# Moving the preparation of quantised weights from the first attention stage to the mixture stage, with loads, reciprocals and first-pass matmuls reordered

**Trace summary.** The page is one execution under the profiler, slowest core; times in us unless marked ns, Lnnn a source line. Parts: engine busy times, 40 slices in busy tenths (PEclk is TensorE's granted clock), DMA queues, the critical chain, the costliest instruction groups (busy, mean ns, idle before and its releaser), DMA issues. The chain is left out here.

```text
span 1344.7 us, 19980 instructions
## 1 busy us (share of the span) xinstructions
PE 1108.7 (82%) x6391; PEld 823.2 (61%) x6398; DVE 822.9 (61%) x1590; ACT 581.4 (43%) x878; POOL 398.1 (30%) x509
## 2 busy tenths in 40 slices
PE   2379867778682799999999956999999999998576
PEld 1145544444451477777777844888888878887254
DVE  1466554454461566555455445777787778777787
ACT  5056533433443344232232234544454445444575
POOL 5122465465423000000000002433343344342562
PEclk9999978877897799999999977999999999999899
DMA  6813323323333121000000021000000000000001
GB/s 201 259 50 110 103 68 106 97 68 113 90 85 99 60 82 59 1 0 0 0 0 1 0 77 49 5 5 9 4 4 8 4 4 4 4 0 0 5 25 35
DMA packets 47646, 63.68 MB, mean 47 GB/s; under 512 B 9472, under 2 KB 37040, under 8 KB 47040
## 3 DMA queue, kind: packets, MB, share of 16 engines
q1 hardware_dynamic: 46864, 62.75, 16.0%
q10 hardware_dynamic: 720, 0.14, 0.1%
HBM read 43.41 MB, written 21.82 MB: 49 GB/s over the span
## 5 line engine op out<-in xcount | busy, mean ns | idle before, releaser
L423 DVE TENSOR_REDUCE a_mx<-a_p 128x2 f32<-128x512 f32 x256 | 165.9, 686 | 111.8 <-PE a_p L306 111.5
L511 ACT ACTIVATE a_probs<-a_p 128x1024 f32<-128x1024 f32 x128 | 123.8, 1020 | 171.7 <-PE a_p L325 171.7
L1699 POOL TENSOR_SCALAR c_ms<-c_ssq 128x4 f32<-128x4 f32 x80 | 16.3, 204 | 588.0 <-DVE c_ssq L1450 588.0
L306 PE MATMUL a_p<-a_kst,a_qst 128*128 128x512 f32 x256 | 119.6, 527 | 69.6 <-DVE a_mx L423 51.7
L1108 ACT ACTIVATE m_sg<-m_g 128x512 f32<-128x512 f32 x68 | 40.7, 598 | 195.2 <-PE m_g L816 195.2
L1007 DVE TENSOR_TENSOR m_sg<-m_sg,m_u 128x512 f32<-128x512 f32 x68 | 46.8, 688 | 127.6 <-PE m_u L816 119.4
L306 PEld LDWEIGHTS a_p<-a_kst,a_qst 128*128 128x128 f32 x256 | 51.4, 219 | 114.1 <-DVE a_mx L423 95.5
L325 PE MATMUL a_p<-a_qst,a_kst 128*128 128x256 f32 x512 | 86.2, 316 | 26.4 <-ACT a_qst L504 24.1
L325 PEld LDWEIGHTS a_p<-a_qst,a_kst 128*128 128x128 f32 x512 | 75.7, 215 | 50.1 <-ACT a_qst L504 33.3
L1291 PE MATMUL c_pj<-c_w_hi,c_in_hi 128*128 128x512 f32 x192 | 84.9, 442 | 10.4 <-DVE c_w_lo L1433 7.1
L1596 ACT ACTIVATE c_sq<-c_pj 128x512 f32<-128x512 f32 x80 | 47.8, 597 | 98.6 <-PE c_pj L1293 98.6
(11 more groups left out here) (251 smaller groups left out, 2772.2 us busy)
## 6 DMA issues: line engine op xcount, KB each, us to landing
a_qk_scratch<-a_split SPq DMA_DIRECT2D x16, 768.0 KB, 3.4
stage<-in_mix_w_dram SPq DMA_DIRECT2D x17, 384.0 KB, 3.1
a_qst<-a_qk_scratch SPq DMA_DIRECT2D x16, 384.0 KB
a_kst<-a_qk_scratch SPq DMA_DIRECT2D x64, 96.0 KB
stage<-in_att_w_dram SPq DMA_DIRECT2D x10, 512.0 KB, 4.0
a_pv_scratch<-a_pvs SPq DMA_DIRECT2D x16, 256.0 KB, 3.2
a_bit_f<-in_bit_w_dram SPq DMA_DIRECT2D x2, 1024.0 KB, 15.3
a_rep_scratch<-a_inv_scratch SPq DMA_DIRECT2D x16, 128.0 KB, 2.5
```

The lines of the kernel that those rows point to most:

```text
L306: nc.tensor.matmul(p1[pair][:], qst[n % 3][:, g, tc * P:(tc + 1) * P], kst[n % 3][:, g, 2 * pair:2 * pair + 2, :], start=True, stop=True). ...
L423: nc.vector.tensor_reduce(mx[:, tc, head:head + 2], p1[pair][:].rearrange("p (h s) -> p h s", h=2), AX.X, ALU.max).then_inc(s["mx_done"], 1)
L511: nc.scalar.activation(probs[tile % 4][:].rearrange("p k c t -> p (k c t)"), p2[tile % 2][:], ACT.Exp).then_inc(s["exp_done"], 1)
```

**Timings so far.**

| | before |
|---|---|
| median of three runs | 1347.74 us |
| profiled execution: its own time, span | 1346.53 us, 1344.7 us |
| busy in the span: PE, DVE, ACT, POOL | 1108.7, 822.9, 581.4, 398.1 us |
| 85 to 115 us: PE, DVE, ACT, POOL busy in 30 us | 26.79, 22.33, 17.57, 10.18 us, granted clock 1.00 |
| 295 to 325 us: PE, DVE, ACT, POOL busy in 30 us | 22.51, 16.15, 12.23, 18.76 us, granted clock 0.78 |

**Computes.**

```python
x = x + tanh(g_xattn[0]) * L0_xattn(layernorm(x), ctx, mask, mask, ...)   # 16 heads of 8, softmax over 256 x 256
x = x + tanh(g_ffn[0])   * L0_ffn(layernorm(x), ...)                      # 8 experts, top 2, and a shared expert
x = x + tanh(g_xattn[1]) * L1_xattn(layernorm(x), ctx, ...)               # 16 query heads, 4 kv heads of 128
x = x + tanh(g_ffn[1])   * L1_ffn(layernorm(x), w_gate, w_up, w_down)     # quantised activations and weights

def _weight_quant(w):                      # used by L1_ffn on each of its three weights
    scale = 1.0 / jnp.clip(jnp.mean(jnp.abs(w)), EPS)
    q = jnp.round(jnp.clip(w * scale, -1.0, 1.0)) / scale
    return w + jax.lax.stop_gradient(q - w)
```

**Modification.** The load, summing and rounding of the three weights of the last stage move out of the first attention. In the mixture they are done one weight in each of groups 1 to 3: ScalarE sums at chunk 5, TensorE spreads the sum at chunk 12, VectorE rounds in three operations at chunks 13 to 15; all three weights pass through one tile. Loops over groups 1 and 2 become plain code, group by group. In the first attention the loads come in six groups of batches in place of four, and the constants in the order of their use. The first pass of batch 0 goes through the larger PSUM tiles, in eight pieces. In each step the four first-pass matmuls of a quarter are placed before, between and after the two second-pass tiles. The reciprocals of a batch are taken and used a step later, and GpSimd and the DMA queue do their parts in another order. The core of the diff:

```diff
-    bit_f = [shared["stage"][:, 0:2 * FF]] + [sb(f"a_bit_f{i}", [P, 2 * FF])[:] for i in (1, 2)]
-    bit_sum = sb("a_bit_sum", [P, 3])
-    ones = sb("a_ones", [P, P])
-    bit_scale = sb("a_bit_scale", [P, 3])
...
-    LOADS = ((0, 1), (1, 4), (4, 8), (8, 16))
+    load_in = [sem(f"load_in{i}") for i in range(6)]
+    LOADS = ((0, 1), (1, 2), (2, 4), (4, 8), (8, 12), (12, 16))
     group_of = [i for i, (a, z) in enumerate(LOADS) for _ in range(a, z)]
     KQ_DMAS = 7
-    PASS1 = 4, 5, 5, 2
...
+            load_group(0)
             sp.dma_start(mask_in, mask.rearrange("b o t -> (b o) t")).then_inc(s["mrow_in"], 16)
-            for dst, src in ((w_sb[:, 2, :], wv), (bv_row[:].unsqueeze(1), bv.partition_broadcast(P)),
-                             (mask_col[:], shared["mask_col_dram"]), (ident[:], shared["ident_dram"]),
-                             (gates[:].unsqueeze(1), shared["gates_dram"].partition_broadcast(P)),
-                             (gate_mask[:], mask_c)):
-                sp.dma_start(dst, src).then_inc(s["consts_in"], 16)
-            wait(sp, s["zero_done"], 5)
+            load_group(1)
...
             sp.dma_start(qm_dram.ap()[:, 0:HEADS0, :],
                          mask_rows[:, 3:4, :].broadcast_to([B, HEADS0, D]).bitcast(F32)).then_inc(s["mstore_in"], 16)
-            load_x(1)
-            load_ctx(1)
-            load_mask(1)
+            sp.dma_start(ident[:], shared["ident_dram"]).then_inc(s["consts_in"], 16)
             store_qk(0)
             load_qk(0)
+            for dst, src in ((w_sb[:, 2, :], wv), (bv_row[:].unsqueeze(1), bv.partition_broadcast(P)),
+                             (mask_col[:], shared["mask_col_dram"])):
+                sp.dma_start(dst, src).then_inc(s["consts_in"], 16)
             store_qk(1)
-            load_x(2)
-            load_ctx(2)
-            load_mask(2)
+            load_group(2)
             load_qk(1)
+            for dst, src in ((gates[:].unsqueeze(1), shared["gates_dram"].partition_broadcast(P)), (gate_mask[:], mask_c)):
+                sp.dma_start(dst, src).then_inc(s["gates_in"], 16)
+            load_group(3)
             store_qk(2)
-            load_x(3)
-            load_ctx(3)
-            load_mask(3)
             load_qk(2)
-            for i in range(3):
-                sp.dma_start(bit_f[i], shared["bit_dram"][i]).then_inc(s["bit_in"], 16)
-            for b in range(B + 2):
+            load_group(4)
+            load_group(5)
+            for b in range(B + 3):
                 if 0 < b and b + 2 < B:
                     store_qk(b + 2)
-                if b >= 2:
+                if 1 <= b <= B:
+                    store_pv(b - 1)
+                if 0 < b and b + 2 < B:
+                    load_qk(b + 2)
+                if 1 <= b <= B:
+                    move_sums(b - 1)
+                if 2 <= b <= B + 1:
                     store_inverse(b - 2)
                 if 1 <= b <= B:
-                    store_pv(b - 1)
-                if b >= 2:
+                    load_sums(b - 1)
+                if 2 <= b <= B + 1:
                     repeat_inverse(b - 2)
-                if 0 < b and b + 2 < B:
-                    load_qk(b + 2)
-                if b >= 2:
                     load_inverse(b - 2)
-                if 1 <= b <= B:
-                    move_sums(b - 1)
-                    load_sums(b - 1)
-            wait(sp, s["bit_chain"], 2 + 9)
...
-                tc, g, pair = i // (2 * GROUPS), i // 2 % GROUPS, i % 2
+                tc, g, pair = i // (2 * GROUPS), i // 2 % GROUPS, 1 - i % 2
...
+            def first_pass1(tile):
+                tc, g = tile // GROUPS, tile % GROUPS
+                if tile == 0:
+                    wait(pe, s["kq_in"], 16 * KQ_DMAS)
+                wait(pe, s["mx_done"], 2 * (tile - 1))
+                for pair in range(2):
+                    last = nc.tensor.matmul(p2[tile % 2][:, pair * 512:(pair + 1) * 512], qst[0][:, g, tc * P:(tc + 1) * P],
+                                            kst[0][:, g, 2 * pair:2 * pair + 2, :], start=True, stop=True)
+                last.then_inc(s["p1_ready"], 2)
...
             project_qk(0)
             project_qk(1)
-            project_qk(2)
-            wait(pe, s["consts_in"], 16 * 6)
+            for tile in range(8):
+                first_pass1(tile)
+                if tile == 3:
+                    project_qk(2)
+            pe.wait_ge(s["consts_in"], 16 * 4)
+            transpose_max(0)
             project_v(0)
-            for i in range(16):
-                pass1(0, i)
-            transpose_max(0)
             for b in range(B):
                 n = b + 1
-                done = 0
+                more = n < B
                 for j in range(GH):
-                    count = PASS1[j] if n < B else 0
+                    if more:
+                        pass1(n, 4 * j)
                     pass2(b, 2 * j)
+                    if more:
+                        pass1(n, 4 * j + 1)
                     pass2(b, 2 * j + 1)
-                    for k in range(count):
-                        pass1(n, done)
-                        done += 1
-                        if k == 1 and j == 0:
-                            project_v(n)
-                        if k == 1 and j == 2 and b + 3 < B:
-                            project_qk(b + 3)
-                    if j == 0 and b == 2:
-                        bit_means()
+                    if more:
+                        pass1(n, 4 * j + 2)
+                    if more and j == 0:
+                        project_v(n)
+                    if j == 2 and b + 3 < B:
+                        project_qk(b + 3)
+                    if more:
+                        pass1(n, 4 * j + 3)
                     if j > 0:
                         weigh(b, j - 1)
-                if n < B:
+                if more:
                     transpose_max(n)
                 weigh(b, 3)
...
+            def first_reduce_max(tile):
+                tc, g = tile // GROUPS, tile % GROUPS
+                dve.wait_ge(s["p1_ready"], 2 * tile + 2)
+                nc.vector.tensor_reduce(mx[:, tc, GH * g:GH * g + GH], p2[tile % 2][:].rearrange("p (h s) -> p h s", h=GH),
+                                        AX.X, ALU.max).then_inc(s["mx_done"], 2)
...
             row_statistics(1)
             normalise(1)
             full_qk(1)
-            normalise(2)
-            full_qk(2)
-            dve.wait_ge(s["consts_in"], 16 * 6)
+            for tile in range(8):
+                first_reduce_max(tile)
+                if tile == 2:
+                    row_statistics(2)
+                    normalise(2)
+                if tile == 4:
+                    full_qk(2)
             value_bias(0)
-            dve.wait_ge(s["gate_done"], 1)
-            nc.vector.tensor_scalar(gate_mask[:].rearrange("p b t -> p (b t)"), gate_mask[:].rearrange("p b t -> p (b t)"),
-                                    gates[:, 0:1], None, ALU.mult).then_inc(s["set_done"], 1)
-            for i in range(16):
-                reduce_max(0, i)
-            row_statistics(2)
-            dve.wait_ge(s["set_done"], 5)
             for b in range(B):
                 n = b + 1
-                done = 0
                 for j in range(GH):
-                    count = PASS1[j] if n < B else 0
-                    for k in range(count):
-                        reduce_max(n, done)
-                        done += 1
-                        if k == 1 and j == 0:
+                    for i in range(4 * j, 4 * j + 4):
+                        if n < B:
+                            reduce_max(n, i)
+                        if i == 2 and n < B:
                             value_bias(n)
-                    if j == 0 and b == 2:
-                        bit_scales()
+                        if i == 5 and b >= 2:
+                            inverse(b - 2)
+                        if i == 5 and b == 1:
+                            dve.wait_ge(s["gate_done"], 1)
+                            nc.vector.tensor_scalar(gate_mask[:].rearrange("p b t -> p (b t)"),
+                                                    gate_mask[:].rearrange("p b t -> p (b t)"),
+                                                    gates[:, 0:1], None, ALU.mult).then_inc(s["set_done"], 1)
+                            dve.wait_ge(s["set_done"], 4)
+                        if i == 5 and b in (0, 3, 6):
+                            row_statistics(3 + b // 3)
                 if b + 3 < B:
                     full_qk(b + 3)
-                if b == 0:
-                    row_statistics(3)
-                if b >= 1:
-                    inverse(b - 1)
-                if b >= 2:
-                    statistics_after(b - 2)
-            inverse(B - 1)
-            statistics_after(B - 2)
-            statistics_after(B - 1)
+                if b >= 3:
+                    statistics_after(b - 3)
+            for b in range(B - 2, B):
+                inverse(b)
```

(149 more changed lines are left out.)

107 lines of the change are left out of this document (50 added, 57 removed).

**Predicted.** The prediction took the slowest ring of engines to set each first-attention step. It summed 60 + 34 + 9 - 3 = 100 us, for 1246 us; tail and unrolled loops made it 1244 us, range 1228 to 1262 us.

**Outcome.** New time over old: 0.9056, so faster.

The changed kernel took 1220.24 us (median of four runs, 1218.47 to 1223.2) against 1347.95 us; the ratio is 0.9056, with a 95% interval of 0.9034 to 0.9077.

The account below looks back on a forecast made before the run.

Parts of the forecast that it names:

- The roundings: First attention: without the 7.1 us GpSimd roundings, nine steps fall from 24.7 to about 18 us, saving 60 us.
- The spread: First attention: first-pass matmuls between second pass and weighing let TensorE work during VectorE's maxima; 0.6 us in 15 steps, 9 us.
- The start: Before the first shift: without waiting for quantised weights and ScalarE's sums, it comes at 38 us, some 34 us earlier.
- The mixture: Mixture: nine roundings cost 13 to 25 us, nearly all in VectorE's gaps; 3 us charged, mostly at chunk 12.
- The way to slower: First attention: roundings only hide DMA round trips, first-pass matmuls wait for reloads, fifteen steps take 25 us; about 1361 us, chance 0.03.

**Why the prediction was too cautious.**

The direction was right: 128 us were saved, 104 forecast, and the time fell below the range. (The terms of the forecast add up to 100 us; its 1246 us follow from the 1346.53 us of the profiled run, and with the median of 1347.74 us they would be 1248.) The main cause of the measured gain, and of the miss, is the step of the first attention: fifteen steps shrank by 100.5 us in all, to 15.03 us each in the plain case, and 69 us had been counted for them. The reordering of matmuls, loads, reciprocals and of GpSimd's work does it: with the preparation of the weights put back and only the reordering kept, the kernel took 1248.59 us, 98 us less than before, and the fifteen steps took 230.1 us, as in the changed kernel (230.0).

- **The roundings, forecast 60 us.** The claim was that nine roundings of 7.1 us on GpSimd lengthen nine steps from 18 to 24.7 us, as they hold up the residue of the next queries and keys. For the kernel before this was right: with only the preparation of the weights moved, the kernel took 1260.44 us, with steps of 17.3 to 18.8 us, 63 us less over the fifteen. But what made them cost their full length was not seen. GpSimd waited in twelve steps, 10.1 to 12.3 us in each, for reciprocals that a DMA queue loaded behind GpSimd's own residue of that step, and made the next residue only then. This is a ring with no slack: GpSimd's residue, its store by the queue, the queue's list up to the reciprocals, and GpSimd again. The changed kernel lets GpSimd use the reciprocals a step later. Nine operations of the same length added to it cost 0.7 us; with GpSimd's old order restored they cost 62 us. So moving the roundings out and opening the ring are not two gains to be added: either one removes the 60 us.
- **The spread, forecast 9 us.** This is the step that failed. The change places the first-pass matmuls before, between and after the second-pass tiles. It was argued that TensorE was busy for 26.79 of 30 us, so that at most a tenth of a step was to be had, and 0.6 us was counted in each of 15 steps. On top of the move, the reordering took 37 us off the fifteen steps (267.1 to 230.0 us), 2.5 us each. Two things were wrong. The busy share is no bound: the changed kernel does the same matmuls in a step of 15.03 us where TensorE had shown 16.13 us of busy time in one of 17.77 us. And the step had two limits of nearly the same length: the ring over GpSimd and the DMA queue (17.5 us on average with the matmuls spread and the ring closed), and the grouped order on TensorE (18.0 us in a plain step with the ring open). With the preparation moved and only the matmuls spread, the kernel took 1259.16 us, its steps 5 us less in all; with only the matmuls grouped again in the changed kernel, it took 1276.55 us. Neither part alone gives much; together they take the step from 17.8 to 15.3 us on average. The prediction priced the spread by itself and did not count the new order of GpSimd at all; with GpSimd's old order alone restored, the changed kernel took 1297.63 us. That its steps of 20.5 to 22.8 us are longer than those of the old ring has not been explained, and the queue's new list and the loads in six groups were not tested by themselves.
- **The reciprocals on VectorE.** Taken a step earlier again, alone, the kernel took 1219.36 us: their place on VectorE is worth nothing. What counts is when GpSimd consumes them.
- **The start, forecast 34 us, measured 26.0.** The mechanism held: with the preparation put back into the changed first attention, the first shift came 30 us later and the kernel took 1248.59 us. The forecast of 38 us for the first shift was 8 us short. Half of that is two zeroings on GpSimd that now fell on VectorE's normalisations, which took 3.57 us in place of 0.41: with the zeroings started behind them, the first shift came at 42.01 us and the kernel took 1216.34 us. The other 4 us were not taken apart.
- **The mixture, forecast -3 us, measured -0.8.** The estimate of 1.4 to 2.8 us for a rounding on VectorE was a little high: 1.22 to 1.28 us. TensorE filled 98.56 of 100 us there after and 97.90 before, so they lie in VectorE's gaps, as was said. Unrolling the loops, which the change needs, did nothing measurable.
- **The way to slower** supposed that DMA round trips set the step and the roundings only hid them. Half of it was true: a DMA ring did set the step, at about 17.5 us without roundings. It did not see that the change opens that very ring.

How busy rows of TensorE mislead is seen in one step of the changed kernel. First the window of a step before, all engines (length, PE, PEld, DVE, ACT, POOL busy, clock, DMA share, GB/s); then a step of the changed kernel, and in it the lines of the first pass, the second pass and the weighing alone (PE, PEld):

```profile
108.86:126.63 17.77, 16.13 (x128) 9.83 (x130) 12.11 (x24) 10.28 (x12) 4.47 (x7) 1.00 0.45 128
...
217.06:232.09 15.03, 14.77 (x126) 9.79 (x129) 12.44 (x23) 10.32 (x12) 6.46 (x10) 1.00 0.51 151
...
217.06:232.09 15.03, 7.32 (x16) 3.01 (x16) 1.00 0.51 151
...
217.06:232.09 15.03, 5.11 (x32) 4.90 (x32) 1.00 0.51 151
...
217.06:232.09 15.03, 4.28 (x68) 1.67 (x71) 1.00 0.51 151
```

The three lines sum to 16.71 us, more than the engine's whole 14.77: their matmuls overlap in the record. In the step of before the same three lines gave 6.55, 4.85 and 4.28 us, so the same sixteen matmuls of the first pass are counted with 6.55 us there and with 7.32 us here. The Trainium skill, page "Perfetto Trace Analysis", section "Identifying the Most-Contended Engine", says that matmul busy time is not a good measure of how near TensorE is to its limit, because pipelined instructions look smaller in the trace. By that rule the cap of a tenth should not have been drawn, and the trace agrees: a step with 16.13 us of busy time became one of 15.03 us. The page's reason is not what is seen here, where the busy time showed too much work and not too little.

What sets the 15.03 us now was not tested. VectorE is busy for 12.44 us of it, TensorE for 14.77, and the longest wait for a DMA in it is 0.6 us.

**What to carry to other kernels.**

An engine that is 30% busy, as GpSimd was here, can still set the pace: look for the ring, by following its longest wait back through the DMA queue to something that the same engine issued in the same step. An operation added inside such a ring costs its whole length (6.9 us for 7.09 here), and the same operation costs next to nothing once the engine that waited takes its data a step later. Where two limits have nearly the same length, removing either shows little, so price such parts together, and do not use TensorE's busy share as the bound on what reordering can give.

**What the runs showed of the hardware.**

- A VectorE tensor_scalar of 128x256 took 0.41 to 0.54 us with no zeroing beside it and 3.57 us when it started 0.09 us behind a GpSimd zeroing of 3.50 us, ending 0.16 us after it; with the zeroing started only after it had ended, it took 0.41 us again. A tensor_reduce of 128x1024 from PSUM that ran beside such a zeroing took 1.22 us, as it did without one. The Trainium skill, page "SBUF — State Buffer", section "Who interferes with whom", says that VectorE in a two-port mode, which a tensor_scalar can enter, and GpSimd lock each other out for a whole instruction, and that whichever issues first holds the ports. The trace agrees, with these numbers; in which mode the tensor_scalar ran, no run here shows.
- A rounding operation of 128x2048 in fp32 took 7.09 us on GpSimd and 1.22 to 1.28 us on VectorE.
